# Norm of x, first queries and small attention moved into the keys stage of a two-layer cross-attention kernel

## The chip, the cores and the metric

One core of a Trainium2 chip runs the whole program. The metric is the device time of one execution in microseconds (us). TensorE (PE in the profile) does matrix products and transposes into PSUM, VectorE (DVE) and ScalarE (ACT) work on PSUM and SBUF, GpSimd (POOL) on SBUF alone, and SyncE (SP) issues DMA transfers between DRAM and SBUF. Engines run their own instruction lists in order and wait on semaphores.

## What is computed

x is 16 batches of 56 tokens of 256 numbers, the context 16 batches of 1500 rows of 128. Two layers of cross-attention and feed-forward add to x. What matters here is the first attention and a part of the second:

```
xn = layernorm(x)
q  = head_norm(xn @ Wq + bq)                       # 16 heads of 16 numbers
k, v = head_norm(y_main @ Wk + bk), y_main @ Wv + bv   # first 1484 rows of each context
kd, vd = head_norm(y_dca @ Wkd + bkd), y_dca @ Wvd + bvd   # last 16 rows: the small attention
x += (softmax(q k^T / 4) v + softmax(q kd^T / 4) vd) @ Wo + bo
...
# second attention: keys y @ L1_Wk in 16 heads of 128, each divided by its rms
```

## The kernel before

The program is a row of stages, and every stage ends with a barrier of all engines. At the front, `phase_setup` (L2657) loads x and the identity, `phase_layernorm` (L419) normalises x and turns it, and `phase_queries0` (L484) makes the first queries in four groups of 224 tokens: product, bias, head norm, two turned copies. One copy, `g.qs`, serves the small attention; the other, `g.q4`, is split in a rounded part and a remainder and stored to DRAM. Beside this, ScalarE and VectorE split the context of batch 0 (L113, L118) and the weights L1_Wk (`wall`; L123, L144), Wk and Wv (`split_first_weights`, L126) in rounded part and remainder.

The keys stage, `phase_keys` (L148), goes over 16 batches of 12 key tiles of 128 rows. For one tile, TensorE makes two units of 1024 columns (`squared_heads`, L286, six products each, for the second attention's norms) into three PSUM slots, and between them the keys and values (L306 to L308) into one PSUM bank, then transposes the normalised keys of six tiles before (L317, `TLAG`). ScalarE squares the units into three buffers (L336), copies keys (L350) and values (L355) out of PSUM, takes the root of two tiles at a time (L362) and copies the transposed keys (L343). VectorE sums the squares of the units (L388) and of the keys (L399) and inverts the roots (L403). GpSimd adds the key bias (L255), squares the keys (L260) and scales them (L268); at tile 4 of a batch it makes the rounded part of the next batch's context (`high_y`, L231), at tile 8 the remainder (`low_y`, L239). Batch 0 and the last four steps are written out; the others run in a loop of two.

SP's step for batch b (L209) waits for the split context of b, stores both parts, loads the context of batch b+2 into the buffer `yT[b % 2]`, waits until all values of b are copied and stores them, waits until all transposed keys of b are copied (`kT_copied`), which is at tile 6 of batch b+1, and stores these.

`phase_dca` (L632) is the small attention: keys of all 16 batches, then four groups of four batches each with scores, softmax, turned probabilities and outputs (`g.od`). At its start SP issues the loads of the next stage (`load_first_keys`, L1554). `phase_attention0` (L1567) follows; its TensorE begins when `sel` (L1818) is cast, and with `maxima` (L1657).

Of the kernel before, what the change touches and what calls it, by code (L numbers as in the profile page):

```python
# [48 lines left out]

def first_splits(nc, g, ctx):
# [11 lines left out]
    g.q4 = sb("q4", [P, 2, 2, T], F32R)  # L71
# [3 lines left out]
    g.w0_in, g.w1_in, g.yT_in = N("w0_in"), N("w1_in"), [N(f"yT_in{i}") for i in range(2)]  # L75
    g.w1_high, g.w0_steps, g.w_split = N("w1_high"), N("w0_steps"), N("w_split")
# [3 lines left out]
def load_splits(sp, g):  # L80
    sp.dma_start(g.wqa[:, :, :], g.a["L0_Wq"]).then_inc(g.wqa_in, 16)
    sp.dma_start(g.qrow[:, :, :], g.a["qrow"]).then_inc(g.wqa_in, 16)
    sp.dma_start(g.cols[:, 0:6], g.a["cols0"]).then_inc(g.wqa_in, 16)
    sp.dma_start(g.yT[0][:, :], g.a["ctxT"][0]).then_inc(g.yT_in[0], 16)
    sp.dma_start(g.ones[:, :], g.a["ones"]).then_inc(g.ones_in, 16)
# [4 lines left out]
    sp.dma_start(g.yT[1][:, :], g.a["ctxT"][1]).then_inc(g.yT_in[1], 16)  # L90
    for dst, src in ((g.blk, "blk"), (g.hmask, "hmask")):
        sp.dma_start(dst[tuple(slice(None) for _ in dst.shape)], g.a[src]).then_inc(g.consts_in, 16)
    for dst, src in ((g.ydT, "ydT"), (g.wkd, "L0_Wkd"), (g.wvd, "L0_Wvd"), (g.bkdrow, "bkd")):
        sp.dma_start(dst[:, :], g.a[src]).then_inc(g.small_in, 16)
# [16 lines left out]
def high_context(act, g):  # L111
    act.wait_ge(g.yT_in[0], 16)
    act.activation(g.yh[0][:, :], g.yT[0][:, :], ACT.Copy).then_inc(g.y_high, 1)  # L113


def low_context(dve, g):
    dve.wait_ge(g.y_high, 1)
    dve.tensor_tensor(g.yl[0][:, :], g.yT[0][:, :], g.yh[0][:, :], ALU.subtract).then_inc(g.y_split, 1)  # L118


def high_weights(act, g):
    act.wait_ge(g.w1_in, 16)
    act.activation(g.wh[:, :], g.wall[:, :], ACT.Copy).then_inc(g.w1_high, 1)  # L123


def split_first_weights(dve, g):  # L126
# [12 lines left out]
    dve.tensor_tensor(g.kvl[:, :], g.wkv[:, :], g.kvh[:, :], ALU.subtract).then_inc(g.w_split, 1)  # L139


def low_weights(dve, g):
    dve.wait_ge(g.w1_high, 1)
    dve.tensor_tensor(g.wl[:, :], g.wall[:, :], g.wh[:, :], ALU.subtract).then_inc(g.w_split, 1)  # L144

def phase_keys(nc, g):  # L148

    with ExitStack() as ctx:
# [10 lines left out]
        v1 = [sb(f"v1{i}", [P, NK, H, HD0 + 1]) for i in range(2)]  # L165
        kT = [sb(f"kT{i}", [P, 2, SEQ0]) for i in range(2)]
        slot = [ctx.enter_context(nc.psum_tensor(f"n_slot{i}", [P, 1024], F32)) for i in range(3)]
        kv = ctx.enter_context(nc.psum_tensor("n_kv", [P, 2 * D], F32))
        tp = ctx.enter_context(nc.psum_tensor("n_tp", [P, 2, P], F32))
        set_up = N("set_up")  # L170
        prod, slot_free, sq_free = N("prod"), N("slot_free"), N("sq_free")
# [4 lines left out]
        y_stored, v_stored, k_stored = two("y_stored"), two("v_stored"), two("k_stored")  # L176
        block = ctx.enter_context(nc.Block())
        by_head = lambda t: t.rearrange("p (h d) -> p h d", h=H)
        rows1 = lambda j: P if j < NK - 1 else KR1
        rows0 = lambda j: P if j < NK - 1 else KR0  # L180

# [4 lines left out]

        held = lambda b: not isinstance(b, int) or 0 <= b < B
# [12 lines left out]
        @block.sync  # L200
        def _(sp):
            for half in range(2):
                for n in range(2):
                    sp.dma_start(g.qcdram[:, :, 2 * half + n, :].rearrange("b p q -> p b q"),
                                 g.q4[:, half, n, :].bitcast(F32).rearrange("p (b q) -> p b q", b=B)).then_inc(g.qc_stored, 16)
# [20 lines left out]
            sp.wait_ge(g.qc_stored, 64)  # L226
# [3 lines left out]
        def _(pool):  # L230
            def high_y(b, i, pair):  # L231
                pool.wait_ge(yT_in[i], 16 * pair + 16)
                if later(b - 1):
                    pool.wait_ge(prod, 2 * NK * (b - 1))
                    pool.wait_ge(y_stored[i], 32 * pair)
                pool.tensor_tensor(yh[i][:, :], yT[i][:, :], g.ones[:, 0:1].broadcast_to([P, SEQ]), ALU.mult)\
                    .then_inc(y_high, 1)

            def low_y(b, i):  # L239
                pool.wait_ge(y_high, b + 1)  # L240
                pool.tensor_tensor(yl[i][:, :], yT[i][:, :], yh[i][:, :], ALU.subtract).then_inc(y_split, 1)
# [4 lines left out]
            pool.wait_ge(set_up, 6)  # L246
            pool.wait_ge(g.ones_in, 16)

            def step(b, i, pair):
                for j in range(NK):  # L250
                    c, _, k = behind(b, i, j, 1)
                    if held(c):
                        n, t = rows0(k), NK * c + k
                        pool.wait_ge(k_copied, t + 1)
# [229 lines left out]
def phase_queries0(nc, g):  # L484
# [4 lines left out]
    with ExitStack() as ctx:  # L489
# [82 lines left out]
        def _(dve):  # L572
# [55 lines left out]
            low_part(3)  # L628

def phase_dca(nc, g):  # L632

# [2178 lines left out]
```

## Time and profile before

| | |
|---|---|
| runs shown, us | 2216.88, 2220.33, 2221.61 (median 2220.33) |
| span of the profiled execution, us | 2217.3 |
| busy: PE, DVE, ACT, POOL | 89%, 78%, 56%, 57% |
| front: x loaded / norm / first queries | 0 to 6.7 / 6.7 to 18.4 / 18.4 to 47.8 |
| keys stage | 48 to 771.3, a batch in 44.1 to 44.2 |
| small attention | 771.3 to 832.5 |

The profiled execution's own time is its span; what lies around the span is not recorded, and the median of the runs is 3.0 us above it. The page gives busy shares, the span in 40 slices with the clock that TensorE was granted (1.00 is 2.4 GHz, 0.50 is 1.2 GHz), the DMA queues and the costliest groups of instructions. Further views of the same trace are the timeline, the waits (who stood idle until whom), busy times in chosen windows and the DMA issues. In a row `out<-in` names the tiles that an instruction writes and reads.

### The profile page before, as it was taken

Reading aid. Unit: us, or ns where it says so; the run is one execution under the profiler, and the core shown is the slowest. Engines: PE = TensorE matmul, PEld = TensorE weight load, DVE = VectorE, ACT = ScalarE, POOL = GpSimd, SP = SyncE. Lnnn points to the kernel's source line nnn. Section 1 sums busy time; section 2 is a strip of 40 time slices with the busy share of each in tenths; the row PEclk is TensorE's granted clock in tenths of the full one; section 3 lists DMA queues with packets and bytes.
Section 4 is the critical chain, followed back from the end, with each engine's and each line's share of the span. In section 5 each row is a group of like instructions: output and inputs, shape, how many; then the busy total and the mean of one; then the engine's idle time right before and its main releaser. Section 6 shows DMA issues by size and latency. Waiting matters only on the chain. (4 is left out here: it accounts for less than half of the span.)

```text
span 2217.3 us, 48982 instructions
## 1 busy us (share of the span) xinstructions
PE 1977.3 (89%) x17887; PEld 1643.0 (74%) x17890; DVE 1729.1 (78%) x2553; ACT 1233.6 (56%) x2132; POOL 1257.4 (57%) x1031
## 2 busy tenths in 40 slices
PE   5999999999999767989988785968999999999775
PEld 3888788878887555777777543757999999999763
DVE  7788888888888657888886434858899999999577
ACT  3788888888888524555655222754444444444443
POOL 0666666666676405445452041545888888989450
PEclk8999999999999877999999887989999999999997
DMA  4433323332332313434341344593232323231230
GB/s 119 156 137 132 129 99 140 127 129 99 145 123 116 136 61 107 165 123 170 135 162 51 133 136 128 142 244 112 87 114 89 111 89 111 89 111 45 91 122 17
DMA packets 117741, 262.34 MB, mean 118 GB/s; under 512 B 48048, under 2 KB 87248, under 8 KB 108480
## 3 DMA queue, kind: packets, MB, share of 16 engines
q1 hardware_dynamic: 113760, 249.03, 32.3%
q10 hardware_dynamic: 2304, 7.34, 0.8%
q0 software_dynamic: 1536, 3.95, 0.5%
q8 instruction: 105, 1.72, 0.3%
q14 instruction: 36, 0.29, 0.0%
HBM read 155.03 MB, written 109.21 MB: 119 GB/s over the span
## 5 line engine op out<-in xcount | busy, mean ns | idle before, releaser
L388 DVE TENSOR_REDUCE rk<-n_sq 128x1024 f32 (+2 forms) x384 | 465.8, 1213 | 123.6 <-ACT n_sq L336 121.1
L336 ACT ACTIVATE n_sq<-n_slot 128x1024 f32<-128x1024 f32 (+1 forms) x384 | 394.5, 1027 | 135.1 <-PE n_slot L296 125.9
L294 PE MATMUL n_slot<-n_wh,n_yh 128*128 128x512 f32 (+1 forms) x768 | 318.4, 415 | 2.0 <-PEq L489 2.0
L296 PE MATMUL n_slot<-n_wh,n_yl 128*128 128x512 f32 (+1 forms) x768 | 303.2, 395 | 0.0
L295 PE MATMUL n_slot<-n_wl,n_yh 128*128 128x512 f32 (+1 forms) x768 | 301.7, 393 | 0.0
L1454 POOL TENSOR_TENSOR p_S<-p_S,a_mb 128x896 f32<-128x896 f32 x94 | 255.2, 2750 | 69.5 <-ACT a_mb L1499 69.5
L1826 DVE TENSOR_REDUCE a_mpart<-a_pre 112x1 f32<-112x512 f32 (+1 forms) x384 | 238.7, 668 | 46.8 <-PE a_pre L1657 44.0
L1454 POOL TENSOR_TENSOR a_S<-a_S,a_mb 128x896 f32<-128x896 f32 (+1 forms) x89 | 240.7, 2741 | 39.3 <-ACT a_mb L1499 39.3
L1760 ACT ACTIVATE a_pr<-a_sc 128x896 f32<-128x896 f32 x192 | 171.8, 917 | 151.2 <-PE a_sc L1686 151.2
L268 POOL TENSOR_TENSOR n_khat<-n_kb,n_rs 128x240 f32<-128x240 f32 x192 | 114.3, 595 | 235.5 <-DVE n_rs L403 235.5
L1512 ACT ACTIVATE p_S<-p_S 128x896 f32<-128x896 f32 x96 | 91.5, 953 | 161.7 <-POOL p_S L1454 158.4
L1512 ACT ACTIVATE a_S<-a_S 128x896 f32<-128x896 f32 x96 | 91.0, 952 | 149.5 <-POOL a_S L1454 142.7
L296 PEld LDWEIGHTS n_slot<-n_wh,n_yl 128*128 128x128 f32 (+1 forms) x768 | 142.5, 186 | 35.3
L1275 PEld LDWEIGHTS a_ob<-a_y,p_S 128*128 128x128 f32 (+1 forms) x1344 | 165.4, 194 | 2.7
L1263 PE MATMUL a_ring<-a_Qh,a_yh 128*128 128x448 f32 (+1 forms) x384 | 156.3, 407 | 12.1 <-DVE a_y L1365 5.6
L1275 PE MATMUL a_ob<-a_y,p_S 128*128 128x129 f32 (+1 forms) x1344 | 166.5, 277 | 0.0
L1275 PEld LDWEIGHTS a_ob<-a_y,a_S 128*128 128x128 f32 (+1 forms) x1344 | 161.6, 191 | 4.3 <-issue 1.9
L1275 PE MATMUL a_ob<-a_y,a_S 128*128 128x129 f32 (+1 forms) x1344 | 163.0, 275 | 1.7 <-issue 1.7
L294 PEld LDWEIGHTS n_slot<-n_wh,n_yh 128*128 128x128 f32 (+1 forms) x768 | 142.7, 186 | 29.1 <-issue 2.3
L295 PEld LDWEIGHTS n_slot<-n_wl,n_yh 128*128 128x128 f32 (+1 forms) x768 | 143.7, 187 | 26.7
L255 POOL TENSOR_TENSOR n_kb<-n_kb,n_kbias 128x256 f32<-128x256 f32 x192 | 141.3, 736 | 5.0 <-ACT n_kb L350 5.0
L1265 PE MATMUL a_ring<-a_Qh,a_yl 128*128 128x448 f32 (+1 forms) x384 | 142.3, 371 | 0.0
(395 smaller groups left out, 4694.7 us busy)
## 6 DMA issues: line engine op xcount, KB each, us to landing
vdram<-n_v SPq DMA_DIRECT2D x16, 1632.0 KB, 5.3
a_v<-vdram SPq DMA_DIRECT2D x16, 1632.0 KB, 7.0
kTdram<-n_kT SPq DMA_DIRECT2D x16, 1484.0 KB, 5.0
a_kT<-kTdram SPq DMA_DIRECT2D x16, 1484.0 KB, 8.0
n_yT<-in_ctxT SPq DMA_DIRECT2D x16, 750.0 KB, 9.3
yhdram<-n_yh SPq DMA_DIRECT2D x16, 750.0 KB, 6.4
yldram<-n_yl SPq DMA_DIRECT2D x16, 750.0 KB, 8.8
a_yh<-yhdram SPq DMA_DIRECT2D x16, 750.0 KB, 4.2
```

The source lines that it names most:

```text
L294: pe.matmul(dst, high, wh[:, cols], start=True, stop=False)
L295: pe.matmul(dst, high, wl[:, cols], start=False, stop=False)
L296: mm = pe.matmul(dst, low, wh[:, cols], start=False, stop=True)
L336: act.activation(sq[0:n, w, :], slot[w][0:n, :], ACT.Square).then_inc(slot_free, 1)
L388: dve.tensor_reduce(g.rk[0:n, b, j, 8 * s:8 * s + 8], sq[0:n, (2 * j + s) % 3, :].rearrange("p (h d) -> p h d", h=8), X, ALU.add)\
L1263: pe.matmul(dst, high, Qh[i][:, cols], start=True, stop=False)
L1265: mm = pe.matmul(dst, low, Qh[i][:, cols], start=False, stop=True)
L1275: mm = pe.matmul(ob[k][:, (q - lo) * (C + 1):(q - lo + 1) * (C + 1)], S[k_][0:n, j, q * P:(q + 1) * P], y1[k_][0:n, j, :], start=(j == 0 a ...
L1454: pool.tensor_tensor(S[1 - i][0:n, j, :], S[1 - i][0:n, j, :], (mb2 if last else mb)[0:n, :], ALU.subtract)\
L1512: act.activation(S[1 - i][0:n, j, :], S[1 - i][0:n, j, :], ACT.Exp).then_inc(p_ready, 1)
L1760: act.activation(pr[0:n, s % 4, :, :], sc[s % 2][0:n, :, 0:HALF], ACT.Exp).then_inc(p_ready, 1)
L1826: dve.tensor_reduce(mpart[:, chunk, k:k + 1], pre[0:QP, unit % 3, 0:hi - lo], X, ALU.max).then_inc(pre_max, 1)
```

## The change

The stages of setup, norm, first queries and small attention are gone; the keys stage does their work. Its first instructions load x in halves and normalise it in a part of the squares' buffer, with the turned x in the PSUM slots. The side work comes in rounds, one at every second key tile from tile 6 on, 13 rounds to a section of four batches, four sections; each round puts a few products or transposes between the keys and values and the second unit of a tile, into the PSUM bank of the key transposes, and ScalarE or VectorE reads them. For this the first eleven batches are written out. There is one context buffer `yT`, loaded by SP in its step for b with the context of b+1. At the last batch SP loads the first keys, values and queries of the next stage, which loads its other constants at its own start (`load_outputs`). The biggest part of the side work keeps its operations; masks of the keys and two steps of the queries go from ScalarE or VectorE to GpSimd, the scores are copied out of PSUM by ScalarE before their maximum is taken.

```diff
-    g.yT = [sb(f"yT{i}", [P, SEQ]) for i in range(2)]
+    g.yT = sb("yT", [P, SEQ])
...
 def phase_keys(nc, g):
+    T0, PERIOD, STRIDE, GB, GT = 6, 13, 2, 4, 2
+    SIDE = 11
+    PROJECT, VALUES, TURN_Z, TURN_D, SCORES, TURN_P = 0, (2, 5), 4, 6, (7, 8), 12
+    OUT = PERIOD + 1
...
         def run(engine, step):
-            step(0, 0, 0)
-            with engine.Fori(0, B // 2 - 2) as u:
+            for b in range(SIDE):
+                step(b, b % 2, b // 2)
+            with engine.Fori(SIDE // 2, B // 2 - 2) as u:
...
         def _(sp):
+            load_first(sp, g)
             sp.dma_start(g.xbuf[0:E * CAP, :], g.a["empty"]).then_inc(g.empty_out, 16)
             sp.dma_start(g.ypairs[0:2 * T, :], g.a["zeros"]).then_inc(g.empty_out, 16)
...
                 sp.wait_ge(y_split, b + 1)
+                if not isinstance(b, int) or b < B - 1:
+                    sp.dma_start(yT[:, :], g.a["ctxT"][b + 1]).then_inc(yT_in, 16)
                 sp.dma_start(g.yhdram[b], yh[i][:, :].bitcast(F32)).then_inc(y_stored[i], 16)
                 sp.dma_start(g.yldram[b], yl[i][:, :].bitcast(F32)).then_inc(y_stored[i], 16)
-                if not isinstance(b, int) or b < B - 2:
-                    sp.dma_start(yT[i][:, :], g.a["ctxT"][b + 2]).then_inc(yT_in[i], 16)
+                if isinstance(b, int) and b in range(2, 2 * G + 1, 2):
...
+                if isinstance(b, int) and b == B - 1:
+                    sp.wait_ge(v_stored[0], 16 * (B // 2))
+                    sp.wait_ge(k_stored[0], 16 * (B // 2))
+                    load_keys(sp, g, 0)
...
                 sp.wait_ge(v_copied, NK * b + NK)
                 sp.dma_start(g.vdram[b], v1[i][:, :, :, :].rearrange("p j h d -> p (j h d)")).then_inc(v_stored[i], 16)
                 sp.wait_ge(kT_copied, NK * b + NK)
                 sp.dma_start(g.kTdram[b], kT[i][:, :, :]).then_inc(k_stored[i], 16)
...
             def high_y(b, i, pair):
-                pool.wait_ge(yT_in[i], 16 * pair + 16)
+                pool.wait_ge(yT_in, 16 * b + 16)
...
-            pe.wait_ge(w_split, 2)
+            pe.wait_ge(w_split, 1)
+
+            def side(t):
+                pe.wait_ge(side_read, rounds(t) - 1)
+                if t > TLAG:
+                    pe.wait_ge(kT_copied, t - TLAG)
...
                         pe.matmul(kv[0:n, :], low, kvh[:, :], start=False, stop=True).then_inc(kv_psum, 1)
+                        if early:
+                            if t in ROUNDS:
+                                side(t)
...
+                                if r == TURN_D:
+                                    pe.wait_ge(zd_ready, s + 1)
+                                    turn(zd)
...
                         squared_heads(j, 1)
...
+                        if early:
+                            pe.wait_ge(side_read, rounds(NK * b + j))
                         for half in range(2):
                             mm = pe.transpose(tp[:, half, 0:n], khat[0:n, k % KH, half * P:(half + 1) * P],
...
+            def exponentials(s):
+                act.wait_ge(d_shifted, 2 * s + 2)
+                act.activation(pr[:, :, :], pr[:, :, :], ACT.Exp).then_inc(d_exp, 1)
...
                     if held(b):
                         squares(1)
+                    if 0 <= s < G and r == 9:
+                        exponentials(s)
                     c, _, k = behind(b, i, j, 2)
...
+            for n in range(0, 4, 2):
+                dve.wait_ge(turned_x, n + 1)
+                dve.tensor_copy(xnT[:, 0, n // 2 * HALF:(n // 2 + 1) * HALF], xps(n)).then_inc(xT_dve, 1)
+                if n == 0:
+                    dve.wait_ge(g.w1_high, 1)
+                    dve.tensor_tensor(wl[:, :], g.wall[:, :], wh[:, :], ALU.subtract).then_inc(w_split, 1)
+            split_first_weights(dve, g)
...
         with nc.cleanup_on_exit(), ExitStack() as context:
-            phase_setup(nc, g)
...
-                    with_normed("l0", lambda: phase_queries0(nc, g), load_splits, centre_queries)
-                    phase_keys(nc, g)
-                first_keys(nc, g, context)
-                phase_dca(nc, g)
-                phase_attention0(nc, g)
+            kept_keys(nc, g, context)
+            with ExitStack() as first:
+                first_stage(nc, g, first)
+                phase_keys(nc, g)
+            first_outputs(nc, g, context)
+            phase_attention0(nc, g)
```

## Rows read from the trace of the kernel before

**Rows 1.** Windows by stage: length, busy us (count) by engine, clock, DMA share, GB/s
```profile
6.70:18.40 11.70, 3.26 (x16) 2.84 (x17) 9.66 (x34) 2.76 (x6) 0.00 (x0) 1.00 0.90 321
18.40:47.80 29.40, 17.39 (x64) 12.18 (x64) 23.86 (x41) 12.68 (x22) 0.00 (x0) 0.71 0.08 22
136.30:180.40 44.10, 44.10 (x204) 35.26 (x203) 35.66 (x47) 35.55 (x67) 28.71 (x38) 1.00 0.32 126
771.30:812.00 40.70, 25.82 (x119) 20.76 (x120) 23.73 (x27) 9.69 (x16) 1.95 (x2) 0.71 0.31 114
812.00:835.00 23.00, 16.53 (x85) 14.34 (x83) 11.24 (x13) 6.26 (x9) 2.47 (x3) 0.65 0.00 0
```

**Rows 2.** Waits in the keys stage, 48 to 756: total us, times, longest
```profile
POOL n_khat L268 <- DVE n_rs L403: 231.1, 94, 3.6
```

**Rows 3.** Timeline, one keys batch, engine by engine: start us, us, engine, line, operation
```profile
332.29 2.69 POOL L236 TENSOR_TENSOR n_yh<-n_yT,ones 128x1500 fp32r<-128x1500 f32 x1
335.75 0.61 POOL L260 TENSOR_TENSOR n_ksq<-n_kb 128x256 f32<-128x256 f32 x1
337.54 0.33 SPq L220 DMA_DIRECT2D kTdram<-n_kT  x1
338.06 0.33 SPq L213 DMA_DIRECT2D yhdram<-n_yh  x1
339.66 1.09 SPq L216 DMA_DIRECT2D n_yT<-in_ctxT  x1
342.62 1.22 DVE L388 TENSOR_REDUCE rk<-n_sq 128x1024 f32 x1 [0.40 <-ACT n_sq L336]
344.89 0.40 PE L306 MATMUL n_kv<-n_kvh,n_yh 128*128 128x512 f32 x1
```

**Rows 4.** Timeline of the front, its ScalarE, VectorE and TensorE
```profile
19.75 1.89 ACT L123 ACTIVATE n_wh<-n_wall 128x2048 fp32r<-128x2048 f32 x1
23.26 2.28 DVE L144 TENSOR_TENSOR n_wl<-n_wall,n_wh 128x2048 fp32r<-128x2048 f32 x1
50.74 0.63 PE L306 MATMUL n_kv<-n_kvh,n_yh 128*128 128x512 f32 x1
```

**Rows 5.** DMA issues, 0 to 850: KB each, us to landing
```profile
x<-in_x SPq DMA_DIRECT2D x1, 896.0 KB, 5.1
```

**Rows 6.** Windows: while Wk and Wv are split
```profile
19.10:21.75 2.65, 2.65 (x8) 1.95 (x7) 2.58 (x8) 2.54 (x2) 0.00 (x0) 1.00 0.59 151
```

**Rows 7.** Timeline of the small attention and of what follows it
```profile
771.37 2.04 PE L676 MATMUL d_pt<-wkd,ydT 128*128 128x256 f32 x4 [6.00 <-PEq L154]
784.07 1.28 ACT L748 ACT_TABLE_LOAD   x1
834.82 0.77 PE L1657 MATMUL a_pre<-a_kh,a_QH 64*112 64x512 f32 x2 [3.17 <-POOL a_QH L1773]
```

**Rows 8.** DMA issues of the batch above, 330 to 352: KB, us to landing
```profile
kTdram<-n_kT SPq DMA_DIRECT2D x1, 1484.0 KB, 5.0
yhdram<-n_yh SPq DMA_DIRECT2D x1, 750.0 KB, 6.4
n_yT<-in_ctxT SPq DMA_DIRECT2D x1, 750.0 KB, 9.5
```

**Rows 9.** Windows: two stretches of the batch above
```profile
336.35:337.10 0.75, 0.75 (x5) 0.62 (x4) 0.73 (x3) 0.75 (x2) 0.01 (x1) 1.00 0.00 0
340.70:343.05 2.35, 2.35 (x12) 1.90 (x11) 1.65 (x2) 2.22 (x6) 0.38 (x1) 1.00 0.99 411
```

**Rows 10.** Windows: granted clock behind and ahead of pauses
```profile
48.00:51.40 3.40, 3.36 (x8) 2.71 (x9) 2.76 (x2) 0.43 (x1) 3.40 (x2) 0.50 0.62 135
757.50:761.40 3.90, 0.90 (x5) 0.51 (x6) 1.78 (x4) 0.98 (x3) 2.98 (x6) 1.00 0.70 295
761.50:771.30 9.80, 2.17 (x8) 0.87 (x6) 1.39 (x4) 1.70 (x5) 0.11 (x1) 0.50 0.37 155
```

**Rows 11.** The page's first line: the profiled span
```profile
span 2217.3 us, 48982 instructions
```

More of the change, by code:

```diff
@@ L185, in behind, with beside @@
             return b - 1, 1 - i, j - lag + NK
+        def beside(b, j):
+            if not isinstance(b, int) or b >= SIDE or (NK * b + j - T0) % STRIDE:
+                return -2, -1
+            return divmod((NK * b + j - T0) // STRIDE, PERIOD)
         held = lambda b: not isinstance(b, int) or 0 <= b < B
@@ L280, in _ @@
         def _(pe):
-            pe.wait_ge(w_split, 2)
+            pe.wait_ge(g.ident_in, 16)
+            for n in range(4):
+                k, half = n % 2, n // 2
+                pe.wait_ge(xn_ready, XH * (half + 1))
+                for t in range(XH):
+                    mm = pe.transpose(xps(n)[:, t * TT:(t + 1) * TT], xn[:, XH * half + t, k * P:(k + 1) * P],
+                                      g.ident[0:TT, 0:TT])
+                mm.then_inc(turned_x, 1)
+            pe.wait_ge(w_split, 1)
@@ new lines, in side, with key_projection, turned_keys @@
+            def side(t):
+                pe.wait_ge(side_read, rounds(t) - 1)
+                if t > TLAG:
+                    pe.wait_ge(kT_copied, t - TLAG)
+            def key_projection():
+                pe.wait_ge(g.small_in, 64)
+                for a in range(2):
+                    mm = pe.matmul(bank[:, a * D:(a + 1) * D], g.ydT[:, a * P:(a + 1) * P], g.wkd[:, :], start=True, stop=True)
+                mm.then_inc(side_psum, 1)
+            def turned_keys():
+                pe.wait_ge(kk_steps, 5)
+                for a in range(2):
+                    for half in range(2):
+                        mm = pe.transpose(bank[:, (2 * half + a) * P:(2 * half + a + 1) * P],
+                                          kk[:, a, half * P:(half + 1) * P], g.ident[:, :])
+                mm.then_inc(side_psum, 1)
@@ new lines, in project, with turn @@
+            def project(s):
+                pe.wait_ge(g.wqa_steps, 4)
+                for a in range(GT):
+                    tok = slice((GT * s + a) * TT, (GT * s + a + 1) * TT)
+                    for k in range(2):
+                        mm = pe.matmul(bank[0:TT, a * D:(a + 1) * D], xnT[:, k, tok], g.wqa[:, k, :],
+                                       start=(k == 0), stop=(k == 1))
+                mm.then_inc(side_psum, 1)
+            def turn(src):
+                for k in range(2):
+                    for a in range(GT):
+                        mm = pe.transpose(bank[:, k * GW + a * TT:k * GW + (a + 1) * TT], src[:, a, k * P:(k + 1) * P],
+                                          g.ident[0:TT, 0:TT])
+                mm.then_inc(side_psum, 1)
@@ new lines, in values, with few_scores @@
+            def values(s, part):
+                pe.wait_ge(rep_ready, s + 1)
+                for k in range(2):
+                    mm = pe.matmul(bank[:, k * D:(k + 1) * D],
+                                   yrep[:, 2 * part + k, :, :].rearrange("p h k -> p (h k)"), g.wvd[:, :],
+                                   start=True, stop=True)
+                mm.then_inc(side_psum, 1)
+            def few_scores(s, part):
+                pe.wait_ge(km_ready, 2 * s + 2)
+                for k in range(2):
+                    b = 2 * part + k
+                    for half in range(2):
+                        mm = pe.matmul(bank[0:NQ, (2 * k + half) * P:(2 * k + half + 1) * P],
+                                       qs[:, half, b * NQ:(b + 1) * NQ],
+                                       km[:, half, b, :, :].rearrange("p h k -> p (h k)"), start=True, stop=True)
+                mm.then_inc(side_psum, 1)
@@ new lines, in turn_few, with few_outputs @@
+            def turn_few(s):
+                pe.wait_ge(d_normed, s + 1)
+                for half in range(2):
+                    for k in range(GB):
+                        mm = pe.transpose(bank[:, (half * GB + k) * NQ:(half * GB + k + 1) * NQ],
+                                          pr[:, k, half * P:(half + 1) * P], g.ident[0:NQ, 0:NQ])
+                mm.then_inc(side_psum, 1)
+            def few_outputs(s):
+                for half in range(2):
+                    for k in range(GB):
+                        mm = pe.matmul(bank[:, (half * GB + k) * NQ:(half * GB + k + 1) * NQ],
+                                       vm[:, k, half * P:(half + 1) * P], pT[:, half, k * NQ:(k + 1) * NQ],
+                                       start=True, stop=True)
+                mm.then_inc(side_psum, 1)
@@ L285, in step @@
                     pe.wait_ge(y_split, b + 1)
+                early = isinstance(b, int) and b < SIDE
                 def squared_heads(j, s):
```

759 lines of the change are left out of this document (354 added, 405 removed).

## The prediction, made before the changed kernel was run

> **What bounds the kernel now.** I read the page's slices first: TensorE is nearly full in most of the span, with two dips that belong to the stages this change dissolves. Then the busy times by stage [rows 1]: in one batch of the keys stage TensorE is busy for all of its 44.1 us, VectorE and ScalarE for 35.6, GpSimd for 28.7. So the keys stage (16 such batches) is paced by TensorE's columns, and whatever is put into it costs either TensorE time or a stall of TensorE. In the first queries (18.4 to 47.8) and in the small attention (771.3 to 832) TensorE is busy for 17.4 of 29.4, 25.8 of 40.7 and 16.5 of 23.0 us, at a mean clock of 0.65 to 0.71 [rows 1]: chains of short steps from engine to engine. Third, the waits of the keys stage [rows 2]: GpSimd's longest wait is on VectorE's inverse roots (3.6 us at most), and no engine there waits for a context transfer. Fourth, the timeline of one batch [rows 3], for the order of GpSimd, SP and ScalarE: the change alters a buffer there.
>
> **What the change removes.** Front: the first product of the values (L306) starts at 50.74 now [rows 4]. Afterwards TensorE needs the split of L1_Wk, then that of Wk and Wv. Ahead of L1_Wk stand x, ident and the context, with it 2734 KB: x's 896 KB took 5.1 us [rows 5], at 321 GB/s [rows 1] that is 2.3 us fixed and 2.8 of transfer, so L1_Wk lands 2.3 + 8.5 us behind the first issue, which I put at 0.8: at 11.6. The rounded copy takes 1.89 and the remainder 2.28 [rows 4]: 15.9. The norm of x, at most 9.7 us of VectorE [rows 1], runs from x's landing near 5 and is as good as over when the remainder can begin. A copy of 0.6 us (an estimate from the 1.89 of one five times as wide) and the six operations on Wk and Wv, 2.65 us [rows 6], follow on VectorE: the values' weights stand at about 19.2. That is 31.5 us earlier; 1 us goes for a colder start: **-30.5** (-28 to -32).
> Small attention: from its first product (771.37) to the first product of the next stage (834.82) [rows 7]. Afterwards that product waits for `sel`, now loaded only at the start of the stage: an estimate of 4.5 us from x's 5.1 [rows 5], and a cast of it, 0.7, so it stands at 776.5: **-58.3** (-57 to -60).
>
> **What it adds on TensorE.** All products and transposes of the two dissolved stages now lie in the stream of a full TensorE. Their busy time at full clock is 17.4 x 0.71 + 25.8 x 0.71 + 16.5 x 0.65 = 41.4 us [rows 1]; weight loads overlap their neighbours there, so I take **+38** (33 to 45). Nothing hides this, except in the stalls below.
>
> **What it adds in waits.** (a) Each of the four sections has an Exp between Sqrts on ScalarE: two table loads of 1.28 us [rows 7] and the Exp of 1024 columns (an estimate of 1.0, about half of the copy of 2048 in [rows 4]) in one tile, 3.6 us, where a tile leaves ScalarE (44.1 - 35.6)/12 = 0.7 us free [rows 1]. Buffers of three products cover the most of it; I take 1.5 us each: 6. (b) The side products share a PSUM bank with the key transposes, so TensorE waits ahead of these until ScalarE or VectorE has read the side result. Sixteen rounds are read by VectorE, late in its tile: 0.3 us each, 5. (c) In batches 1 and 3 such a round falls on tile 6, behind the stall below: TensorE then stops already at the transposes of tile 6, is freed 2 us earlier in the chain below, and has 5.1 us to go to the values of tile 8: 3 us each, 6. Together **+17** (5 to 35).
>
> **Costed at nothing.** GpSimd's part of the side work (four operations of 512 columns a section) fits into its wait for the roots, 231 us in all [rows 2]; without that cover it would be some 5 us a section. SP stores the queries of a section behind the context load of batches 2, 4, 6 and 8 and so holds up only stores that nobody waits for; in the last batch it loads the first keys, values and queries of the next stage ahead of the last stores, which only the stage's end awaits. The two zero-fills stand ahead of the second context, 8.4 MB in all at 321 GB/s: it lands near 31, read near 36, four tiles of 3.7 us and a little behind the first values. Eleven batches are written out instead of looped: fetching them is at worst hidden less well, within (5 to 35) above.
>
> **What it adds without saying so: the context buffer.** Two buffers yT become one. Before, SP's step b loads the context of batch b+2; now it loads that of b+1. But SP's step b begins only when step b-1 has ended, that is when the last transposed keys of batch b-1 have been copied and their store is issued: 337.54 in the batch shown, in its tile 6 [rows 3]. GpSimd reads this context (L236) in tile 4 of the same step: at 332.29 [rows 3]. GpSimd's program is not changed there, so it now stands at tile 4 until the transfer lands. In step 0 SP is early enough; in steps 1 to 14 it is late: 14 times.
> Price of one: call the store's issue K (337.54). The yT transfer is now second behind it. The transfer that is second now, yh, of the same 750 KB, is issued at 338.06 and lands 6.4 us later [rows 3, 8]: K + 6.9. Bounds: K + 5.5, if it took as long as the store of 1484 KB in front, and K + 11.6, where yT lands now as the fourth (issued at 339.66, 9.5 to land) [rows 3, 8]. Behind the wait are queued, on GpSimd, the bias and the squares of tile 4. VectorE waits for these in tile 5 and so sums no more products; ScalarE then stands at the root of tiles 4 and 5, and TensorE at the values of tile 8 (L306), whose PSUM bank ScalarE has not emptied. The chain back: context to squares 332.29 to 336.36 = 4.07 [rows 3]; VectorE's short sum and inverse 0.75 [rows 9], two sums of products 2 x 1.22 [rows 3], a second short sum 0.4; ScalarE's root to the second copy of tile 7, 2.35 [rows 9]; together 10.0 us. TensorE restarts at K + 16.9. It would have come to these values at 344.89 = K + 7.35 [rows 3]. The stall is 9.5 us, and nothing later gives it back, as TensorE paces the stage: 14 x 9.5 = **+133** (8.1 to 14.2 each; 113 to 145 for landings up to K + 7.7, the same bytes at the rate of the four transfers).
> The Trainium skill (Trainium Kernel Development and Optimization, Best Practices) asks for double buffers early, so that a transfer overlaps with compute; this change takes one away, and by that rule the sum would keep this term. The rows agree as far as they go: with two buffers no wait for the transfer shows.
>
> **The clock.** When dense work ended, TensorE's granted clock stayed at full for 757.5 to 761.4 and was at 1.2 GHz (0.50) in 761.5 to 771.3; at the start of the keys stage, out of a pause, it was at 1.2 GHz for 48.0 to 51.4, and TensorE then did 8 products in 3.4 us [rows 10] that take 44.1 x 8 / 204 = 1.7 us in a full batch [rows 1]. A pause of 9.5 us is long beside the first, so I let each stall end in such a restart: 1.7 x 14 = **+23** (0, if the clock holds, to 48, at twice the price).
> The Trainium skill (TensorE: Matmul & The Clock Gate, HAM oscillation) tells of a kernel whose TensorE waited for a transfer in each round and began each round at the low clock; by that rule this term is paid in every batch, without it it is nothing.
>
> **The sum.** -30.5 - 58.3 + 38 + 17 + 133 + 23 = +122. The profiled span is 2217.3 [rows 11], so 2339.5; the median of the runs shown, 2220.33, is 3.0 above that span, so 2342.
>
> **The rivals.** First, *faster*: the rings of products (three PSUM slots, three square buffers) and GpSimd's slack swallow the late context. It decides where TensorE reaches the values of tile 8 later than they are free, so if the transfer landed before K - 2.6, which no row allows as its issue is at K + 0.5; only if SP's order is not what I read. Then the terms 133, 23 and (c) fall: 122 - 162 = -40, 2180 us. For it: two removed stages worth 89 us, and engines at 80%. Against it: the order of three lines.
> Second, *slower still, VectorE paces*: the side work brings at most 23.7 + 11.2 + 23.9 = 59 us to VectorE [rows 1] over 9.3 batches, 6.3 each, to 35.7: 42, and it idles some 12 us in each stall: 54, against TensorE's 44.1 + 4.1 + 9.5 + 1.7 = 59. From 5 us of further waits a batch on, VectorE paces; if they are 10, nine batches cost 5 more: 2387 us.
> Third, *the transfer lands as late as now* (K + 11.6): 4.7 more in 14 batches, 2408 us.
>
> **How the numbers follow.** The forecast has 0.80, the first rival 0.10 (a tenth of it with no difference left that can be measured), the second 0.06, the third 0.04. The forecast's own ends: low -32 - 60 + 33 + 5 + 113 + 0 = +59, 2279; high -28 - 57 + 45 + 35 + 145 + 48 = +188, 2408; not all terms go one way. A range of 2265 to 2395, a little past the low end, leaves out the first rival and the far ends of the others. A difference of 0.2%, some 4 us, is what a measurement can tell from no change. Faster 0.09, within 0.2% 0.01, slower 0.90.
>
> **What would show it.** Waits: GpSimd on the context transfer, 14 times, about 12 us each (332.29 to K + 6.9), and TensorE's values on ScalarE's copy, about 9.5 us in the same batches. Clock: 1.2 GHz once a batch from batch 1 on. Batches of some 59 us with side work and 55 in the last five. First values product near 19, the next stage's first product some 5 us after the keys stage. Wrong I am if GpSimd never waits for the context, or if it does and TensorE runs on; a size is wrong if the transfer takes more or less than 6.9 us from the store.

## The result, and the profile after

The changed kernel takes 2373.93 us (median; 2372.88 to 2376.39) beside 2220.33 for the kernel before: ratio 1.0699, interval 1.0684 to 1.0714. It is slower, as forecast, and inside the range, but 32 us beyond the forecast of 2342. Its profiled span is 2371.1 us, 153.8 more than before [rows 11]; the sum said 122.

The page's span, and TensorE's busy tenths and clock by slices:

```profile
span 2371.1 us, 47231 instructions
...
PE   6788888777888888589999977596999999999875
...
PEclk9899989988988899799999978798999999999987
```

TensorE no longer fills the first 16 slices, which the keys stage takes, and the clock is at 8 tenths in seven of them. The waits from 0 to 900 (total us, times, longest):

```profile
POOL n_khat L325 <- DVE n_rs L786: 235.3, 85, 6.9
POOL n_yh L260 <- DMA n_yT<-in_ctxT: 180.9, 13, 16.8
DVE n_rs L782 <- POOL n_ksq L317: 179.1, 20, 13.9
ACT n_rs L624 <- DVE n_rs L782: 164.0, 25, 13.6
PEld n_tp L494 <- POOL n_khat L325: 141.5, 17, 14.0
...
PE n_tp L494 <- POOL n_khat L325: 73.8, 7, 11.7
```

The first line is GpSimd's old wait for the roots [rows 2]. The others are new and have one cause: GpSimd waits some 14 us a time for the context transfer (`n_yT`; the fourteenth wait ends at 900.6), VectorE for GpSimd's squares, ScalarE for VectorE's sums, and TensorE at the key transposition (L494). One batch without side work in the timeline (it answers to [rows 3]):

```profile
771.73 0.59 POOL L325 TENSOR_TENSOR n_khat<-n_kb,n_rs 128x240 f32<-128x240 f32 x1
...
777.46 0.33 SPq L245 DMA_DIRECT2D kTdram<-n_kT  x1
777.84 0.43 SPq L223 DMA_DIRECT2D n_yT<-in_ctxT  x1
...
786.28 2.69 POOL L260 TENSOR_TENSOR n_yh<-n_yT,ones 128x1500 fp32r<-128x1500 f32 x1 [13.96 <-DMA n_yT<-in_ctxT]
...
790.37 0.42 DVE L782 TENSOR_REDUCE n_rs<-n_ksq 128x16 f32<-128x256 f32 x1 [13.94 <-POOL n_ksq L317]
...
793.67 0.32 ACT L624 ACTIVATE n_rs<-n_rs,n_eps 128x32 f32<-128x32 f32 x1 [12.80 <-DVE n_rs L782]
793.90 0.36 ACT L582 ACTIVATE a_kT<-n_tp 128x256 f32<-128x256 f32 x1
...
794.41 0.66 PE L494 MATMUL n_tp<-ident,n_khat 128*128 128x128 f32 x2 [10.93 <-ACT a_kT L582]
794.72 0.78 PE L442 MATMUL n_slot<-n_wh,n_yh 128*128 128x512 f32 x1
```

K is 777.46. The transfer lands at 786.28 = K + 8.8, the chain runs through the four engines, and TensorE goes on at K + 16.95 after 10.93 us of idleness. It had stopped at tile 7's key transposition, whose bank ScalarE has not emptied because it stands at a root. In half of the steps the waits view puts this stop down to GpSimd's scaled keys (L325); but by the kernel's code the key wanted there is the second of its batch, which GpSimd scaled at 771.73, ahead of its own wait, so the copy at 793.90 is what TensorE stood for. The transfers of this batch (KB, us to landing; compare [rows 8]):

```profile
kTdram<-n_kT SPq DMA_DIRECT2D x1, 1484.0 KB, 5.9
n_yT<-in_ctxT SPq DMA_DIRECT2D x1, 750.0 KB, 8.4
yhdram<-n_yh SPq DMA_DIRECT2D x1, 750.0 KB, 9.8
```

Windows (length, busy us by engine, clock): that batch, the stretch behind its pause, and eight batches with side work.

```profile
777.46:835.54 58.08, 47.15 (x206) 37.41 (x205) 35.58 (x47) 35.88 (x67) 28.70 (x38) 0.88 0.25 95
...
794.50:800.20 5.70, 5.70 (x15) 4.54 (x16) 4.57 (x7) 4.34 (x9) 3.56 (x6) 0.50 0.00 1
```
```profile
98.54:606.12 507.58, 407.01 (x1870) 320.27 (x1869) 321.16 (x426) 316.57 (x580) 244.71 (x317) 0.90 0.25 91
```

From K = 662.58 to K = 949.13 lie five batches without side work: 57.3 us each, beside 44.2 before (the kernel before issues its stores of keys from 116.20 to 735.35 in 14 batches). Of the 13.1 us, 10.8 are the pause (mean of the five, 10.60 to 10.98) and the other 2.3 are put down to the half clock behind it, which an experiment below tests. The eight batches with side work take 63.4 us each (forecast: 59, and 55 without). The front, VectorE, GpSimd and TensorE (it answers to [rows 4]):

```profile
10.52 1.38 DVE L654 TENSOR_SCALAR n_sq<-x,n_mv,n_xrs 112x256 f32<-112x256 f32 x4
...
12.02 4.43 DVE L654 TENSOR_SCALAR n_sq<-x,n_mv,n_xrs 112x256 f32<-112x256 f32 x4
...
12.20 3.46 POOL L265 TENSOR_TENSOR n_yl<-n_yT,n_yh 128x1500 fp32r<-128x1500 f32 x1 [4.78 <-ACT n_yh L506]
...
16.91 2.27 DVE L661 TENSOR_TENSOR n_wl<-n_wall,n_wh 128x2048 fp32r<-128x2048 f32 x1
...
22.29 0.50 PE L457 MATMUL n_kv<-n_kvh,n_yh 128*128 128x512 f32 x1
```

And the end of the stage: the last store of keys is issued at 979.99, and the next stage issues the load of `sel` at 985.53; its cast and the stage's first product:

```profile
988.43 1.52 DVE L1813 CAST a_sel<-a_sel 112x512 fp32r<-112x512 f32 x1 [2.25 <-DMA a_den<-in_den]
...
990.01 0.77 PE L1652 MATMUL a_pre<-a_kh,a_QH 64*112 64x512 f32 x2 [10.38 <-DVE a_sel L1813]
```

The ledger, measured beside forecast: front 50.74 to 22.29 = **-28.45** (-30.5). First values product to the last store of keys, 714.99 before, 957.70 now, **+242.7** (133 + 23 + 38 + 17 = 211). Last store to next stage, 69.09 before, 10.02 now, **-59.1** (-58.3). The rest -1.4 (0). So the miss lies in the keys stage. Of its 242.7, 14 x 13.1 = 183 are pauses and clock (forecast 156); the remaining 59 are side work (55).

### The profile page after: what moved, and what is told of

Read it like the earlier page. It is cut to its first block and busy times, and to the rows that moved or that the text cites. A ratio compares the mean times of both kernels' runs of the same rounds, so it can differ in the third digit from the quotient of the medians.

```text
span 2371.1 us, 47231 instructions
## 1 busy us (share of the span) xinstructions
PE 1994.7 (84%) x17887; PEld 1648.7 (70%) x17890; DVE 1717.8 (72%) x2547; ACT 1241.7 (52%) x2140; POOL 1281.8 (54%) x1048
## 5 line engine op out<-in xcount | busy, mean ns | idle before, releaser
L760 DVE TENSOR_REDUCE rk<-n_sq 128x8 f32<-128x1024 f32 (+1 forms) x384 | 460.9, 1205 | 141.2 <-ACT n_sq L575 139.4
L442 PE MATMUL n_slot<-n_wh,n_yh 128*128 128x512 f32 (+1 forms) x768 | 332.9, 434 | 1.0 <-DVE n_wl L661 1.0
L444 PE MATMUL n_slot<-n_wh,n_yl 128*128 128x512 f32 (+1 forms) x768 | 310.2, 404 | 0.0
L443 PE MATMUL n_slot<-n_wl,n_yh 128*128 128x512 f32 (+1 forms) x768 | 310.1, 404 | 0.0
L325 POOL TENSOR_TENSOR n_khat<-n_kb,n_rs 128x240 f32<-128x240 f32 x192 | 114.2, 595 | 263.8 <-DVE n_rs L786 263.8
L494 PE MATMUL n_tp<-ident,n_khat 128*128 128x128 f32 (+1 forms) x384 | 77.6, 286 | 173.7 <-POOL n_khat L325 73.8
L782 DVE TENSOR_REDUCE n_rs<-n_ksq 128x16 f32<-128x256 f32 x192 | 78.4, 408 | 194.0 <-POOL n_ksq L317 194.0
L494 PEld LDWEIGHTS n_tp<-ident,n_khat 128*128 128x128 f32 (+1 forms) x384 | 52.6, 147 | 209.1 <-POOL n_khat L325 156.4
L444 PEld LDWEIGHTS n_slot<-n_wh,n_yl 128*128 128x128 f32 (+1 forms) x768 | 147.8, 192 | 37.0
L442 PEld LDWEIGHTS n_slot<-n_wh,n_yh 128*128 128x128 f32 (+1 forms) x768 | 148.7, 194 | 29.4 <-DVE n_wl L661 1.3
L443 PEld LDWEIGHTS n_slot<-n_wl,n_yh 128*128 128x128 f32 (+1 forms) x768 | 149.2, 194 | 26.6
## 6 DMA issues: line engine op xcount, KB each, us to landing
yldram<-n_yl SPq DMA_DIRECT2D x16, 750.0 KB, 10.5
```

The source lines that it names most:

```text
L442: pe.matmul(dst, high, wh[:, cols], start=True, stop=False)
L443: pe.matmul(dst, high, wl[:, cols], start=False, stop=False)
L444: mm = pe.matmul(dst, low, wh[:, cols], start=False, stop=True)
L494: mm = pe.transpose(tp[:, half, 0:n], khat[0:n, k % KH, half * P:(half + 1) * P], g.ident[0:n, 0:n])
L760: dve.tensor_reduce(g.rk[0:n, b, j, 8 * s:8 * s + 8], sq[0:n, (2 * j + s) % 3, :].rearrange("p (h d) -> p h d", h=8), X, ALU.add)\
```

## Experiments

The theory: one order of three lines on SP makes the context late, GpSimd's wait holds the queue behind it, and this is most of the loss. The rivals: the side work itself, by VectorE or by its rounds; or the transfer's traffic.

### The late buffer alone, in the kernel before

```diff
-    g.yT = [sb(f"yT{i}", [P, SEQ]) for i in range(2)]
+    g.yT = [sb("yT", [P, SEQ])] * 2
...
                 sp.wait_ge(y_split, b + 1)
+                if not isinstance(b, int) or b < B - 1:
+                    sp.dma_start(yT[0][:, :], g.a["ctxT"][b + 1]).then_inc(yT_in[0], 16)
...
-                if not isinstance(b, int) or b < B - 2:
-                    sp.dma_start(yT[i][:, :], g.a["ctxT"][b + 2]).then_inc(yT_in[i], 16)
```

> The kernel before with one context buffer instead of two, loaded where the changed kernel loads it (the context of batch b+1 first in step b, behind the wait for the last key transposition of batch b-1); no other part of the change, so no side work. Theory (the late transfer alone makes the stall): 2220.3 + 14 x 13.3 = 2406 us, batches of 57.4 us like the changed kernel's last ones. With the stall of the forecast, 9.5 + 1.7 us a step: 2377 us. Rival (the pause needs the side work or another part of the change): about 2220 us.

Measured: 2416.28 us, ratio 1.0892 (1.0874 to 1.0910). A batch in the windows, and its restart:

```profile
703.28:761.37 58.09, 46.86 (x206) 37.26 (x205) 35.57 (x47) 35.89 (x67) 28.71 (x38) 0.88 0.25 95
```
```profile
777.89 0.66 PE L316 MATMUL n_tp<-ident,n_khat 128*128 128x128 f32 x2 [10.73 <-ACT n_kT L342]
```

The same stop at the same transposition, with no side work at all: 14 x (58.1 - 44.2) = 195 of the 197 us. The late buffer is sufficient for the stall; the rival falls.

### The same buffer, loaded early, in the changed kernel

```diff
-                if not isinstance(b, int) or b < B - 1:
-                    sp.dma_start(yT[:, :], g.a["ctxT"][b + 1]).then_inc(yT_in, 16)
+                if isinstance(b, int) and b == 0:
+                    sp.dma_start(yT[:, :], g.a["ctxT"][1]).then_inc(yT_in, 16)
...
                 sp.dma_start(g.vdram[b], v1[i][:, :, :, :].rearrange("p j h d -> p (j h d)")).then_inc(v_stored[i], 16)
+                if not isinstance(b, int) or b < B - 2:
+                    sp.wait_ge(y_split, b + 2)
+                    sp.dma_start(yT[:, :], g.a["ctxT"][b + 2]).then_inc(yT_in, 16)
                 sp.wait_ge(kT_copied, NK * b + NK)
                 sp.dma_start(g.kTdram[b], kT[i][:, :, :]).then_inc(k_stored[i], 16)
```

> The changed kernel with one transfer moved: the context of batch b+2 is loaded in step b, after the store of the values and ahead of the wait for the last key transposition, as soon as GpSimd has split batch b+1; the changed kernel loads it one step later, behind that wait. Theory (late transfer): GpSimd no longer waits for the context at tile 4, the pauses of TensorE of 11.2 us and the slow clock behind them (2.7 us, worked out from product spacings of 0.43 and 0.23 us) go in all 14 steps, so 2373.9 - 14 x 13.3 = 2188 us, and keys batches without a round of side work last 44 to 45 us instead of 57.4. Rival (VectorE or the rounds of side work pace the batches): about 2374 us, with batches of 57 us that no engine waits in for a transfer. Rival (the transfer now runs beside the stores of the values and is late anyway): some 5 us of wait per step stay, about 2260 us.

Measured: 2192.38 us, ratio 0.9887 (0.9869 to 0.9905): it beats the kernel before as well as the changed one. Eight batches with side work, and one without:

```profile
98.79:503.19 404.40, 391.58 (x1870) 309.39 (x1869) 325.12 (x427) 315.45 (x580) 246.25 (x318) 1.00 0.31 114
547.33:591.51 44.18, 44.18 (x206) 35.43 (x205) 35.86 (x48) 35.89 (x67) 28.81 (x39) 1.00 0.32 126
```

Batches without side work are back at 44.18 with TensorE busy throughout; 181.6 us went with three moved lines. One buffer is enough here: in the second batch shown the load is issued at 567.98, takes 7.7 us to land, and is read at 586.21. It still pays -28 and -59 for side work of 61 us (10.5 from the first values product to the first store of keys, 76.0 beside 65.5 us; 50.3 in the next eight batches, 404.40 beside 354.09, from 116.20 to 470.29 in the kernel before).

### The transfer one place earlier

The load at the top of SP's step goes as in the kernel above; the new place:

```diff
                 sp.wait_ge(kT_copied, NK * b + NK)
+                if not isinstance(b, int) or b < B - 2:
+                    sp.wait_ge(y_split, b + 2)
+                    sp.dma_start(yT[:, :], g.a["ctxT"][b + 2]).then_inc(yT_in, 16)
                 sp.dma_start(g.kTdram[b], kT[i][:, :, :]).then_inc(k_stored[i], 16)
```

> The changed kernel with one transfer moved by one place only: the context of batch b+2 is issued ahead of the store of the transposed keys of batch b, not behind it, and still behind the wait for their last copy. So it lands as the first of the four transfers, by x's 5.1 us for 896 KB some 4.6 us behind K (5.5 if the store shares with it), where it landed at K + 8.8. Theory (each us of landing is a us of the pause): 3.3 to 4.2 us less in 14 steps, 2315 to 2328 us. Rival (the pause is set by the order of the queues, not by the landing): about 2374 us.

Measured: 2333.13 us, ratio 1.0516 (1.0485 to 1.0546), 41 us less: 2.9 a step, and 5 us above the expected range. The transfers, then GpSimd and TensorE:

```profile
kTdram<-a_kT SPq DMA_DIRECT2D x1, 1484.0 KB, 8.8
n_yT<-in_ctxT SPq DMA_DIRECT2D x1, 750.0 KB, 5.5
```
```profile
805.30 2.69 POOL L263 TENSOR_TENSOR n_yh<-n_yT,ones 128x1500 fp32r<-128x1500 f32 x1 [10.82 <-DMA n_yT<-in_ctxT]
...
813.42 0.66 PE L497 MATMUL n_tp<-ident,n_khat 128*128 128x128 f32 x2 [7.59 <-ACT n_kT L585]
```

GpSimd's wait fell by 3.1 us (13.96 to 10.82) and TensorE's by 3.3 (10.93 to 7.59). The transfer is ready 3.3 us earlier (5.5 us behind the last copy of the keys instead of 8.8), so the landing sets the pause, near one for one.

### The same late transfer, read later

```diff
-                        if j == 4:
+                        if j == 10:
                             high_y(b + 1, 1 - i, pair + i)
-                        if j == 8:
+                        if j == 11:
                             low_y(b + 1, 1 - i)
```

> The changed kernel, its transfer as late as it is, but GpSimd reads the new context later: the rounding at tile 10 instead of tile 4, the remainder at tile 11 instead of tile 8. Theory (not the late landing costs, but that GpSimd's key squares and VectorE, ScalarE and TensorE are queued behind its wait): GpSimd comes to tile 10 at some K + 17 us, the context landed at K + 8.8, so no wait for it is left. The remainder is then ready some 4 us into the next batch, which TensorE waits for: 2373.9 - 14 x (13.3 - 4) = 2244 us, at best 2188. Rival (the transfer itself disturbs the stage wherever it is read): about 2374 us.

Measured: 2295.17 us, ratio 1.0336 (1.0312 to 1.0359): 79 us less, not 130. GpSimd waits for no transfer any more; TensorE waits once a batch for the remainder (first row), and a batch without side work takes 51.14:

```profile
693.76 0.79 PE L442 MATMUL n_slot<-n_wh,n_yh 128*128 128x512 f32 x1 [4.79 <-POOL n_yl L265]
```
```profile
667.86:719.00 51.14, 46.35 (x206) 36.91 (x205) 35.95 (x48) 36.02 (x67) 28.57 (x39) 0.93 0.29 108
```

51.14 - 44.2 = 6.9: the 4.8 of the row and 2.1 at a low clock behind it (0.50 from 693.76 to 698.00), which my 4 us had left out. And the late read gives step 0 such a wait too, where the changed kernel had none: the first values product to the first store of keys takes 83.0 us instead of 76.3. So 14 x 6.2 - 7 = 80, beside the 79 measured. The place of the read in GpSimd's order decides between 13.1 and 6.9 us a batch with the same transfer at the same time. The traffic by itself is not the cause.

### TensorE kept busy in the pause

```diff
+                        if j == 7 and (not isinstance(b, int) or 0 < b < B - 1):
+                            pe.wait_ge(slot_free, 2 * NK * b + 14)
+                            for _ in range(85):
+                                pe.matmul(slot[1][:, 0:256], yh[i][:, 0:P], wh[:, 0:256], start=True, stop=True)
                         pe.wait_ge(k_hat, t + 1)
```

In the changed kernel first:

> The changed kernel with 85 products of 256 columns (some 9.8 us by half of the spacing of 0.23 us) added on TensorE in each of the 14 paused steps, where it stops: at tile 7, ahead of the key transposition. They go into a product buffer that is overwritten next, so nothing of the result changes. The pause stays, but TensorE is busy in it. Theory (the slow clock behind the pause costs 2.7 us a step on the path): 2373.9 - 14 x 2.7 = 2336 us, no stretch at half clock behind the pauses. Rival (behind the pause ScalarE, VectorE and GpSimd have work to catch up and set the pace, so the slow clock is hidden): about 2374 us, also with the full clock.

Measured: 2385.32 us, ratio 1.0746 (1.0728 to 1.0764), 11 us more, which neither forecast. A batch without side work, and batch 1, where a round of side work stops TensorE at tile 6, ahead of the added products:

```profile
850.28:905.45 55.17, 54.42 (x291) 45.60 (x290) 35.08 (x47) 35.42 (x67) 28.67 (x38) 1.00 0.27 101
99.01:173.89 74.88, 59.49 (x311) 48.82 (x310) 41.49 (x55) 41.25 (x73) 29.97 (x39) 0.91 0.20 74
```

The first is 2.1 us shorter than without the products, at full clock. The second is 10.4 us longer than in the changed kernel (64.49, from 98.54 to 163.03): there they came behind the pause. The total settles nothing, so the same lines went into the kernel with the late buffer alone:

> The kernel before with the one late context buffer (2416.3 us, no side work) and in it the 85 products of 256 columns at tile 7 of the 14 paused steps, ahead of the key transposition where TensorE stops. In the changed kernel the same products shortened the batches without side work from 57.4 to 55.2 us, but in batches with a round of side work at tile 6 or 7 they stood behind the pause and lengthened it, so that run did not settle the sum. Theory (the slow clock behind the pause costs some 2.3 us a step, and nothing else sets the pace there): 2416.3 - 14 x 2.3 = 2384 us and batches of 55.7 instead of 58.0 us. Rival (the slow clock is hidden behind the other engines' arrears): about 2416 us.

Measured: 2390.38 us, ratio 1.0771 (1.0745 to 1.0796), 26 us less than the 2416.28 without them. One batch and its pause:

```profile
739.63:795.27 55.64, 54.87 (x291) 45.56 (x290) 35.13 (x47) 35.31 (x67) 28.70 (x38) 1.00 0.26 99
```
```profile
745.26 10.35 PE L315 MATMUL n_slot<-n_wh,n_yh 128*128 128x256 f32 x85
756.38 0.41 PE L320 MATMUL n_tp<-ident,n_khat 128*128 128x128 f32 x2 [0.77 <-ACT n_kT L346]
```

The batch is 2.3 us shorter than the 58.0 without the products (mean of K = 239.42 to 819.25, ten batches), the granted clock 1.00. The ten batches in the same steps are shorter by the same 2.3 us in the mean (55.7). So the half clock costs 1.9 (medians) to 2.3 us (profile) a pause, and the other engines' arrears do not hide it.

### The side work: products twice, products cut, no exponential

All three are made in the kernel with the early load, where no pause covers the rounds. The first two edits stand here for one group of products; the others are changed alike.

```diff
-                for k in range(2):
-                    mm = pe.matmul(bank[:, k * D:(k + 1) * D],
...
+                for again in range(2):
+                    for k in range(2):
+                        mm = pe.matmul(bank[:, k * D:(k + 1) * D],
...
```

> The kernel with the early transfer, and in it every round's group of side products and transpositions on TensorE issued twice into the same place (the first values key projection, done once, and its transposition stay single). Waits, copies and the other engines' side work are as they were, so the difference to the kernel with the early transfer is what the side products cost on the path. By the forecast's term: +38 us (33 to 45). Rival (they lie beside waits of TensorE for the other engines): +0 to +10 us. Rival (each round is a chain through the one side buffer, so that longer products hold up the copies behind them as well): above +60 us.

```diff
-                for k in range(2):
+                for k in range(1):
                     mm = pe.matmul(bank[:, k * D:(k + 1) * D],
...
```

> The kernel with the early transfer (2192.4 us), every group of side products in the sections cut to its first product or transposition (one in place of 2, 4 or 8), waits and the other engines' side work unchanged. It leaves out most of the first queries' and the small attention's sums, which its time must be read with. By TensorE's busy time in the eight batches from 98.8 to 503.2 this removes 25.7 of 34.6 us. If the side products cost the forecast's 38 us: -28, 2164. If they cost the 21 us that issuing them twice added: -16, 2176. Rival (the rounds cost by their waits alone): about 2192.

```diff
-                act.activation(pr[:, :, :], pr[:, :, :], ACT.Exp).then_inc(d_exp, 1)
+                act.activation(pr[:, :, :], pr[:, :, :], ACT.Copy).then_inc(d_exp, 1)
```

> The kernel with the early transfer (2192.4 us), ScalarE's exponential of the small attention replaced by a copy of the same size, so that ScalarE keeps one table in the keys stage; it leaves out the exponential. Forecast's term (a): four sections at 1.5 us each, so 2186 us (0 to -12). Rival (the buffers of three products cover the whole of it): 2192 us.

Measured: twice 2213.59 us (ratio 0.9976, 0.9963 to 0.9989), cut 2190.13 (0.9853, 0.9831 to 0.9874), no exponential 2182.18 (0.9828, 0.9809 to 0.9847), beside 2192.38. The same eight batches (first to ninth store of keys) of the kernel before, with products twice, cut, and without the exponential:

```profile
116.20:470.29 354.09, 354.09 (x1634) 283.47 (x1634) 288.03 (x377) 287.36 (x536) 229.67 (x305) 1.00 0.32 124
```
```profile
100.49:526.85 426.36, 417.70 (x2106) 336.72 (x2105) 324.14 (x427) 316.26 (x580) 246.20 (x318) 1.00 0.29 108
```
```profile
101.15:496.57 395.42, 373.72 (x1687) 288.55 (x1686) 324.48 (x427) 314.53 (x580) 247.27 (x318) 0.99 0.31 117
```
```profile
99.27:493.67 394.40, 389.00 (x1870) 308.63 (x1869) 325.24 (x427) 305.25 (x572) 246.49 (x318) 1.00 0.31 117
```

With the early load the eight batches cost 50.3 us more than before: 37.5 of TensorE's busy time and 12.8 of idleness. Twice: busy +26.1, idle -4.2, length +22.0, between the forecast's +38 and the first rival's +10. Cut: busy -17.9, idle +8.9, length -9.0, below both expected savings. So products and waits lie partly beside each other: what is taken off the products comes back by half as waiting, most of it for VectorE's reading of the shared bank (at the key transposition 12.5 us in these batches, 4.9 without the cut). Why 236 products and transpositions add 37.5 us of busy time when they come in, and 26.1 when they are issued again, was not tried. In the cut kernel's total most of the 9 us is missing (2.3 by median), since it spends 9 us more behind the keys stage, on other numbers; that was not pursued. Without the exponential's two table loads a section the eight batches are 10.0 us shorter, not 6 (10.2 by median). The replaced exponentials themselves took as long as the copies (1.06 and 1.05 us), and the eight loads 8 x 1.28 = 10.3 us: they are paid nearly in full, and the buffers cover none of them.

### The front: GpSimd's remainder behind the norm

```diff
+            pool.wait_ge(xn_ready, NT)
             low_y(0, 0)
```

> The changed kernel with GpSimd's first remainder (of context 0) held back until VectorE has scaled all of x. In the changed kernel four of VectorE's scalings took 4.43 us beside that remainder (12.20 to 15.66), the four ahead of it 1.38, and the remainder of L1_Wk started at 16.91, some 3 us later than forecast. Theory (the two engines shut each other out of SBUF while both read it): the second four take 1.4 us as well, GpSimd's remainder starts near 13.5, and VectorE's remainder of L1_Wk, with both inputs in SBUF, is now the one that is held up or stretched: it ends not before 17 us and the first values product gains at most 2 of its 3 us. Rival (the second four are slow by themselves, because TensorE or ScalarE read at the same time): they take 4.4 us again. Rival (VectorE is held up only in the scalings): 1.4 us, the remainder of L1_Wk at 14.0 to 16.3, the first values product at 19.3 instead of 22.3.

Measured (one time, 2380.49 us; only the front is read from this run):

```profile
12.65 1.38 DVE L655 TENSOR_SCALAR n_sq<-x,n_mv,n_xrs 112x256 f32<-112x256 f32 x4
...
14.12 3.37 POOL L265 TENSOR_TENSOR n_yl<-n_yT,n_yh 128x1500 fp32r<-128x1500 f32 x1 [6.70 <-DVE n_sq L655]
...
15.23 4.40 DVE L662 TENSOR_TENSOR n_wl<-n_wall,n_wh 128x2048 fp32r<-128x2048 f32 x1 [0.67 <-ACT n_wh L509]
...
22.73 0.57 PE L458 MATMUL n_kv<-n_kvh,n_yh 128*128 128x512 f32 x1
```

The scalings are back at 1.38 us, and now the remainder of L1_Wk takes 4.40 instead of 2.27: from GpSimd's end (17.49) it has 2.1 us left, about all of its work. In both runs VectorE stood still until GpSimd's subtraction had finished, and that took its usual time (3.46 and 3.37; 3.39 to 3.46 in all sixteen batches of the changed kernel). Nothing was gained, 22.73 instead of 22.29, though x's second half was also read 0.6 us later here (9.08 instead of 8.45). The two rivals fall.

## Why the prediction was right, and where its steps missed

- **The mechanism held, and most sizes came out too small.** SP issues the late context behind K, GpSimd stands at tile 4 through steps 1 to 14, and the queues behind it stop TensorE. Each link has its row, the early load takes all of it away, and the late buffer alone brings it into a kernel without the change. The first rival (2180, the wait swallowed) falls; so does the second, VectorE as the pace, for without the transfer's wait the batches shrank with VectorE's work unchanged.
- **"TensorE at the values of tile 8 ... 344.89 = K + 7.35" was the wrong place.** It stops earlier, at the transposition of tile 7 near K + 6, because ScalarE at the blocked root also owes the copy of the transposed keys. I had followed one of TensorE's dependences on ScalarE and not another, though the two lie in the same tile.
- **"K + 6.9" was mis-sized:** K + 8.8. The price came from a store (6.4 us [rows 8]) in the same place of the queue, with the same bytes. The load took 8.4 and the store ahead of it 5.9 instead of 5.0. Of the third rival's lateness (K + 11.6) two of 4.7 us came true. The chain behind it was shorter than worked out (8.1 us instead of 10.0), as the copy that TensorE waits for comes 0.2 us behind the root, so that the restart at K + 16.95 agrees with the forecast's K + 16.9 by two opposite errors: luck. The earlier stop then makes the pause 10.8 us in the mean instead of 9.5: 14 x 1.3 = 18 of the 32 us missed.
- **The clock, "1.7 x 14":** 2.3 in the profile, 1.9 to 2.3 in the run with the added products. Another 8 us of the miss, by the profile. The sign and the place hold: the Trainium skill (TensorE: Matmul & The Clock Gate, HAM oscillation) expects such a restart in each round, and the batches of both kernels with the late buffer agree (0.50 in 794.50 to 800.20).
- **Products, "+38", and waits, "+17":** together 59 for 55 (61 where no pause covers them). With the early load the 61 are some 44 us of busy time and 17 of idleness, so both terms look near; but they are not two independent prices, as cutting the busy time by half gave only half of that half. And the 17 is partly luck: term (a) was 10 instead of 6, "cover the most of it" being the step that failed. Term (c), 3 us each in batches 1 and 3, shows as pauses of 13.62 and 13.1 us, ended by VectorE, beside 10.8. Term (b) was not tried alone.
- **The front, "as good as over when the remainder can begin":** it was not. The subtraction that the change gives to GpSimd shut VectorE out for 3 us; before, VectorE did it itself and GpSimd stood idle until 47.85, so no row showed the conflict. Of the 3.4 us by which the remainder of L1_Wk began late (16.91 for 13.5), 2 are this; the rest is L1_Wk itself, whose rounding began at 12.93 instead of 11.6. The 1 us for a colder start was not needed, as the first values product waits for its weights. -28.45 instead of -30.5.
- **The small attention** came out near, -59.1 for -58.3, and by the step named: the product waits for the cast of `sel`. But its two sizes were off in opposite ways: 2.9 us from the issue to the cast (985.53 to 988.43) instead of 4.5, and a cast of 1.52 instead of 0.7.
- **The rule of double buffers** (the Trainium skill, Trainium Kernel Development and Optimization, Best Practices), which I let speak for the price: one buffer with an early load leaves no wait at all here, so what was lost is the overlap, not the second buffer.

## What to carry to other kernels

When a buffer is taken away, write down for its next load which wait stands ahead of it in its queue, and when the reader comes; the engine that reads it holds up everything queued behind it, and TensorE stops at the first of its dependences on that chain, so list all of them. If a buffer must go, issue the load where the old contents are dead and no late wait stands ahead of it: here three lines were worth 182 us and turned a loss of 7% into a gain of 1.1%. Where small work is put between large, its TensorE time and its waits cover each other, and a cut in one comes back in the other.

## What the runs showed of the hardware

- A subtraction on GpSimd kept VectorE out until its end: four scalings took 4.43 us beside it and 1.38 without it; a subtraction of VectorE's 4.40 and 2.27. A sum of VectorE beside the same subtraction in the keys stage (686.51, GpSimd from 684.43 to 687.86) took its usual 1.22. The Trainium skill (SBUF — State Buffer, Who interferes with whom) describes this as a lock on a shared pair of ports held for the whole instruction, where the order of issue decides who waits; both runs agree as far as they go, with VectorE as the one that waits each time; no run here shows GpSimd waiting.
- A pause of 4.8 us was followed by a half clock as well as one of 10.9 us, at nearly the same price (2.1 and 2.3 us a batch).
- A load of 750 KB behind a store of 1484 KB landed 8.4 us after its issue, a store of 750 KB in the same place 6.4 [rows 8]; ahead of that store the load took 5.5 and the store 8.8. Why load and store together are slower was not tried.
